# Moving the copy of V from ScalarE to VectorE, behind the ropes, and calling an early normalisation tail sooner

## The chip, the cores and the metric

The kernel runs on the 8 cores of one Trainium2 chip. Each core works alone on 2 of the 16 sequences; the cores share no data. The metric is the device time in microseconds of the slowest core. The cores form two dies (0 to 3, 4 to 7).

## What is computed

One transformer layer with the norm behind each branch, on x of 16 x 2048 x 1024:

```python
x = _layernorm(x + _L0_attn_ref(x, Wq, Wk, Wv, Wo))   # 16 heads of 64, rope, causal softmax
x = _layernorm(x + _L0_ffn_ref(x, w1, b1, w2, b2))    # binarized w1, w2; gelu; 4096 wide

def _L0_attn_ref(x, Wq, Wk, Wv, Wo):
    Q, K, V = (split_heads(jnp.einsum('bsd,od->bso', x, W)) for W in (Wq, Wk, Wv))
    Q = _apply_rope(Q, cos, sin); K = _apply_rope(K, cos, sin)
    probs = softmax(where(causal, Q @ K.T / 8, -inf))
    return jnp.einsum('bsd,od->bso', probs @ V, Wo)
```

## The kernel before

The kernel writes five instruction streams, one for each engine, from one program text; each engine runs its stream in the order of that text. A token stands for a semaphore value: `kb.op(engine, ..., waits=[...])` waits for the tokens named and returns its own. No planner chooses the order.

**Stages.** For each of the two sequences of a core: a projection stage (`for t in range(NT)`, 16 tiles of 128 tokens), a short stage that works out the bounds of the scores, and an attention stage. Then come the binarizing of both weights and the feed-forward part in 8 pieces of 512 tokens.

**Projection stage, tile t.** TensorE runs 16 matmuls each for Q (into psA's first half), K (psA's second half) and V (psB). ScalarE copies q (L284, `qc`) and k (L288, `kc`) to SBUF as bf16. TensorE transposes x of tile t+1 (L237, `emit_xtr`) into psA's second half. ScalarE copies v from psB (L294, `vev`), then the transposed x (L244, `emit_xfm`, into `x_fm`), which the matmuls of t+1 read. VectorE turns q by the rope in six operations (L311 to L321, `emit_rope`); ScalarE squares it (L327) and VectorE sums the squares by head (L331, `emit_norm`); then the same for k. At the end of the iteration `emit_tr(t-1)` transposes q of the tile before (L351) into psE, copied by VectorE (L358, `qev`), and k (L364) into psB, copied by ScalarE (L372, `kev`). GpSimd casts the loaded x (L229).

The waits around psB: the V matmuls of tile t wait for `vev(t-1)` and `kev(t-2)` (L260). The k transposes of tile t-1 write the same buffer and wait for `vev(t)`, since `emit_tr` is called with t-1:

```python
waits=[pv[("ropekf", s, tt)],
       pv.get(("vev", s, tt + 1)),
       pv.get(("kev", s, tt - 1))] if hp == 0 else ())
```

In TensorE's stream the order is: Q, K, V matmuls of t; x transposes of t+1; q and k transposes of t-1; Q, K, V matmuls of t+1. In ScalarE's: q, k and v copies, x_fm copy, Square of q, Square of k, k copy of t-1. In VectorE's: rope q, sum, rope k, sum, q copy of t-1.

**Attention stage.** `for Ts` runs over 4 groups of 512 queries, `for hp` over 8 pairs of heads, `for k` over nk = 4, 8, 12, 16 blocks of 128 keys. A key step has two score matmuls (L593; L604 adds the mask), two matmuls with v for the step before (L563) and two exponentials on ScalarE (L616). `kstep` rises by 2 in each step. Work that is due later is put into `queue`, and at the head of each step up to two entries are called whose due number `kstep` has reached, first in, first out. After the last key step of a pair three entries are put in: two that take the reciprocal of the sums by Ln and Exp on ScalarE (due 1 and 2 later), and `norm_tail` (due 7 later), in which VectorE splits the reciprocal into two bf16 rows (L658, L661), TensorE spreads them over 64 partitions (four matmuls, L669), VectorE copies (L680) and multiplies (L686, L695), and a DMA moves the odd head's half. After the last pair of a group `make_woln` puts in eight pieces of output projection (L482, L494) and layer norm, which wait for the last tail.

Of the kernel before, what the change touches and what calls it, by code (L numbers as in the profile page):

```python
# [83 lines left out]
def build_program(cfg):  # L84
    NSEQ, S, D, H, DK, FF, SUP = (cfg[k] for k in
                                  ("NSEQ", "S", "D", "H", "DK", "FF", "SUP"))
    NT = S // 128
# [63 lines left out]
    v_tm4 = v_tm.rearrange("p (t h c) -> p t h c", h=H, c=65)  # L151
# [37 lines left out]
    psB = nc.alloc_psum_tensor("psB", [128, 1024], F32).ap()  # L189
# [4 lines left out]
    kb = KB(nc)  # L194
    T, V, Sc, Sy, G = "tensor", "vector", "scalar", "sync", "gpsimd"

    def program():
        pv = {}
# [12 lines left out]
        t_vones = kb.op(V, lambda e: e.memset(v_tm4[:, :, :, 64:65], 1.0))  # L211
# [7 lines left out]
        for s in range(NSEQ):  # L219
# [29 lines left out]
            for t in range(NT):  # L249
# [12 lines left out]
                for wb, po, ww in ((wq_b, 0, w_q), (wk_b, 1024, w_k),  # L262
                                   (wv_b, None, w_v)):
                    mm = None
                    for half in range(2):
                        for dc in range(NDC):
                            def mmf(e, dc=dc, wb=wb, po=po, half=half):
# [7 lines left out]
                            mm = kb.op(T, mmf,  # L275
                                       waits=ww if (dc == 0 and half == 0)
                                       else ())
                    qkv_reg.append(mm)
                mm = qkv_reg[2]
# [5 lines left out]
                             waits=[qkv_reg[0], pv.get(("trq", s, t - 2)),  # L285
                                    pv.get(("qsq", s, t - 2))])
                pv[("qc", s, t)] = t_qc
                t_kc = kb.op(Sc, lambda e, kro=kro: e.copy(kro, psA[:, 1024:2048]),  # L288
                             waits=[qkv_reg[1], pv.get(("trk", s, t - 2)),
                                    pv.get(("ksq", s, t - 2))])  # L290
                pv[("kc", s, t)] = t_kc
                if t + 1 < NT:
                    emit_xtr(t + 1)
                t_vev = kb.op(Sc, lambda e: e.copy(  # L294
                    v_tm4[:, t, :, 0:64],
                    psB.rearrange("p (h c) -> p h c", c=64)),
                    waits=[mm, t_vones if (s == 0 and t == 0) else None])
                pv[("vev", s, t)] = t_vev
                if t + 1 < NT:
                    emit_xfm(t + 1)  # L300

                def emit_rope(buf, cast_tok):
# [41 lines left out]
                ksq, rnk = emit_norm(kn2[:, t * H:(t + 1) * H], kro)  # L344
                pv[("ksq", s, t)] = ksq
                pv[("kn2r", s, t)] = rnk
                def emit_tr(tt):
                    qro2, kro2 = qslots[tt % 2], kslots[tt % 2]
                    trq = None
                    for hp in range(NPAIR):  # L350
                        trq = kb.op(T, lambda e, hp=hp, qro2=qro2: e.matmul(  # L351
                            psE[:, hp * 128:(hp + 1) * 128],
                            qro2[:, hp * 128:(hp + 1) * 128], ident,
                            start=True, stop=True),
                            waits=[pv[("ropeqf", s, tt)],
                                   pv.get(("qev", s, tt - 1))] if hp == 0 else ())
                    pv[("trq", s, tt)] = trq
                    t_qev = kb.op(V, lambda e, tt=tt: e.tensor_copy(  # L358
                        q_fm.rearrange("p (hp q) -> p hp q", q=S)[:, :, tt * 128:(tt + 1) * 128],
                        psE.rearrange("p (hp q) -> p hp q", q=128)), waits=[trq])  # L360
                    pv[("qev", s, tt)] = t_qev
                    trk = None
                    for hp in range(NPAIR):
                        trk = kb.op(T, lambda e, hp=hp, kro2=kro2: e.matmul(  # L364
                            psB[:, hp * 128:(hp + 1) * 128],
                            kro2[:, hp * 128:(hp + 1) * 128], ident,
                            start=True, stop=True),
# [3 lines that stand above are left out]
                    pv[("trk", s, tt)] = trk  # L371
                    t_kev = kb.op(Sc, lambda e, tt=tt: e.copy(  # L372
                        k_fm.rearrange("p (hp q) -> p hp q", q=S)[:, :, tt * 128:(tt + 1) * 128],
                        psB.rearrange("p (hp q) -> p hp q", q=128)), waits=[trk])
                    pv[("kev", s, tt)] = t_kev
                if t > 0:
# [9 lines left out]
                waits=kn_all)  # L386
# [4 lines left out]
                       waits=[m2, pv[("kev", s, NT - 1)], t_ones])  # L391
# [4 lines left out]
                       waits=[m4])  # L396
# [4 lines left out]
                       waits=[m5, pv[("qc", s, NT - 1)], pv[("kc", s, NT - 1)]])  # L401
            m7 = kb.op(Sc, lambda e: e.copy(kmrow[0:1, 0:H], psA[0:1, 0:H]),
                       waits=[m6])
# [4 lines left out]
                       waits=[m8])  # L408
# [4 lines left out]
                waits=[m9] + [pv[("qn2r", s, t)] for t in range(NT)])  # L413
# [4 lines left out]
            for c2 in range(NC2):  # L418
# [6 lines left out]
                    waits=[mt1])  # L425
# [3 lines left out]
            for c2 in range(NC2):  # L429
# [6 lines left out]
                    waits=[me])  # L436
# [3 lines left out]
                    waits=[mf, t_ones])  # L440
# [7 lines left out]
                waits=[mg] + [pv[("kn2r", s, t2)] for t2 in range(NT)])  # L448
# [3 lines left out]
                        waits=[m11])  # L452
            m13 = kb.op(V, lambda e: e.tensor_scalar_mul(mbb2, mbb2, -SCALE),
                        waits=[m12])
# [87 lines left out]
            queue = []  # L542
            kstep = [0]
            for Ts in range(NSUPQ):
                q0 = Ts * QS * 128
                qw = QS * 128
                nk = Ts * QS + QS
                for hp in range(NPAIR):
                    h = 2 * hp + 1
# [80 lines left out]
                    if True:  # L630
# [78 lines left out]
                            pv[("aopair", hp)] = (aevE, t_ao)  # L709
                        queue.append((kstep[0] + 1, mk_rfn(0, pvm0)))  # L710
                        queue.append((kstep[0] + 2, mk_rfn(1, pvm1)))
                        queue.append((kstep[0] + 7, norm_tail))
                queue += [(kstep[0], fn) for fn in make_woln(Ts)]
            for _, go in queue:
                go()
# [357 lines left out]
```

How the kernel before makes its waits and increments, by code:

```python
    def _waits(self, waits):  # L48
        for tok in waits:
            if tok is None:
                continue
            if isinstance(tok, (list, tuple)) and tok and \
                    isinstance(tok[0], (list, tuple)):
                self._waits(tok)
                continue
            sem_name, val = tok
            if val > self.last_wait[sem_name]:
                self.eng[self.cur].wait_ge(self.sems[sem_name], val)
                self.last_wait[sem_name] = val
# [1 line left out]
    def op(self, engname, emit, waits=()):  # L61
        sem = {"tensor": "ct", "vector": "cv", "scalar": "cs",
               "gpsimd": "cg"}[engname]
        self.n[sem] += 1
        tok = (sem, self.n[sem])
        if self.cur == engname:
            self._waits(waits)
            emit(self.eng[engname]).then_inc(self.sems[sem], 1)
        return tok
# [1 line left out]
    def dma(self, engname, sem, out, in_, waits=()):  # L71
        self.n[sem] += 16
        tok = (sem, self.n[sem])
        if self.cur == engname:
            self._waits(waits)
            self.eng[engname].dma_start(out=out, in_=in_).then_inc(self.sems[sem], 16)
        return tok
```

## Time and profile before

| | us |
|---|---|
| median of the two runs | 3652.89 |
| the two runs | 3624.33, 3681.44 |
| the profiled execution, its own time | 3623.57 |
| its span, slowest core (3) | 3622.0 |
| spans of the eight cores | 3604.8 to 3622.0 |
| busy: TensorE, ScalarE, VectorE, GpSimd | 2531.8, 1502.6, 1007.3, 233.0 |

The projection stages run from about 70 to 296 us and from about 1119 to 1345 us. Times of day are us from the start of the span. Engines: PE is TensorE, PEld its weight loads, DVE VectorE, ACT ScalarE, POOL GpSimd. PEclk and "granted clock" are TensorE's clock as a share of 2.4 GHz. A name such as RB or RQ is a large SBUF buffer in which several of the tiles named above lie. A busy matmul group includes the tail of its last matmul, so starts are the better measure of its pace.

### The profile page before, as it was taken

Reading aid. Unit: us, or ns where it says so; the run is one execution under the profiler, and the core shown is the slowest. Engines: PE = TensorE matmul, PEld = TensorE weight load, DVE = VectorE, ACT = ScalarE, POOL = GpSimd, SP = SyncE. Lnnn points to the kernel's source line nnn. Section 1 sums busy time; section 2 is a strip of 40 time slices with the busy share of each in tenths; the row PEclk is TensorE's granted clock in tenths of the full one; section 3 lists DMA queues with packets and bytes.
Section 4 is the critical chain, followed back from the end, with each engine's and each line's share of the span. In section 5 each row is a group of like instructions: output and inputs, shape, how many; then the busy total and the mean of one; then the engine's idle time right before and its main releaser. Section 6 shows DMA issues by size and latency. Waiting matters only on the chain.

```text
span 3622.0 us, 33689 instructions; the slowest of 8 cores (3604.8 to 3622.0 us)
## 1 busy us (share of the span) xinstructions
PE 2531.8 (70%) x11026; PEld 1018.7 (28%) x11026; DVE 1007.3 (28%) x1392; ACT 1502.6 (41%) x2338; POOL 233.0 (6%) x375
## 2 busy tenths in 40 slices
PE   2996575777866977576858843119797797887976
PEld 1442121222213432121212212114343343433432
DVE  0664323222124653323131136210202202112022
ACT  0555273755842545363738826233213122122130
POOL 0000000000000000000000001111120110201101
PEclk9995666777877985667778765559898898998988
DMA  7100101000011110101010025343321322323212
GB/s 131 42 24 4 44 10 45 7 21 31 3 32 64 36 47 12 43 11 42 4 43 9 4 83 186 110 123 104 128 93 71 122 100 103 95 94 137 86 55 93
DMA packets 68825, 225.35 MB, mean 62 GB/s; under 512 B 12210, under 2 KB 16306, under 8 KB 67634
## 3 DMA queue, kind: packets, MB, share of 16 engines
q0 software_dynamic: 32960, 117.46, 11.0%
q1 hardware_dynamic: 35698, 105.74, 8.3%
q8 instruction: 95, 1.56, 0.2%
q14 instruction: 72, 0.59, 0.1%
HBM read 185.42 MB, written 41.94 MB: 63 GB/s over the span
## 4 chain that ended last, share of the span: by engine, by line
PE 53%; DVE 16%; ACT 12%; issue 10%; DMA 7%; another core or an unknown queue 1%; DVEq 1%; SPq 0%; POOL 0%; ACTq 0%; POOLq 0%
PE psA L593 7%; PE psB L896 6%; PE psA L928 6%; PE psE L896 6%; PE psB L563 5%; PE psE L563 5%; DMA RS<-xs 4%; PE psA L482 4%; PE psE L928 3%; PE psB L928 3%; ACT RB L616 3%; ACT RS L636 2%; DMA RW<-w 2%; ACT RB L327 2%; PE psA L604 2%
## 5 line engine op out<-in xcount | busy, mean ns | idle before, releaser
L616 ACT ACTIVATE RB<-psA,kn 128x512 bf16<-128x512 f32 (+3 forms) x1280 | 711.5, 626 | 296.9 <-PE psA L593 198.5
L593 PE MATMUL psA<-RQ 64*128 64x512 bf16 (+3 forms) x1280 | 371.7, 438 | 206.5 <-ACT RB L616 196.5
L482 PE MATMUL psA<-RW,RB 128*128 128x512 bf16 x512 | 186.7, 530 | 235.1 <-DVE RS L494 195.3
L896 PE MATMUL psB<-RW,RQ 128*128 128x512 bf16 x1024 | 266.2, 407 | 119.7 <-ACT RW L903 108.8
L947 DVE TENSOR_TENSOR RS<-psA,b2s 128x1024 f32<-128x1024 f32 x16 | 18.8, 1219 | 920.4 <-PE psE L928 920.4
L928 PE MATMUL psA<-RW 128*128 128x512 bf16 x1024 | 262.8, 379 | 7.4 <-ACT RW L903 7.4
L269 PE MATMUL psA<-RW,RB 128*128 128x512 bf16 x1024 | 230.6, 384 | 42.1 <-DMA RW<-woT 28.8
L563 PE MATMUL psE<-RB,RQ 128*65 128x512 bf16 (+3 forms) x640 | 241.0, 457 | 16.9 <-ACT RB L616 15.3
L896 PE MATMUL psE<-RW,RQ 128*128 128x512 bf16 x1024 | 250.1, 388 | 0.0
L563 PE MATMUL psB<-RB,RQ 128*65 128x512 bf16 (+3 forms) x640 | 239.9, 454 | 9.7 <-ACT RB L616 8.0
L593 PEld LDWEIGHTS psA<-RQ 64*128 64x128 bf16 x1280 | 88.3, 97 | 554.1 <-issue 540.3
L869 ACT CAST RW<-psA 128x1024 bf16<-128x1024 f32 x32 | 32.4, 1012 | 444.0 <-PE psA L864 444.0
L658 DVE CAST RS<-RS 1x1024 bf16<-1x1024 f32 x64 | 43.6, 681 | 607.8 <-ACT RS L642 607.8
L76 POOL DMA_DIRECT2D RW<-bw2s x256 | 137.5, 538 | 990.3 <-PE psA L928 966.4
L896 PEld LDWEIGHTS psB<-RW,RQ 128*128 128x128 bf16 x1024 | 103.9, 103 | 256.7 <-issue 150.3
L519 ACT ACTIVATE stat<-stat,epsb 128x1 f32<-128x1 f32 x32 | 9.4, 295 | 385.7 <-DVE RS L514 385.7
L482 PEld LDWEIGHTS psA<-RW,RB 128*128 128x128 bf16 x512 | 58.7, 123 | 359.8 <-issue 343.1
L928 PE MATMUL psE<-RW 128*128 128x512 bf16 x512 | 152.3, 379 | 0.0
L928 PE MATMUL psB<-RW 128*128 128x512 bf16 x512 | 152.3, 379 | 0.0
L903 ACT ACTIVATE RW<-psB,b1s 128x512 bf16<-128x512 f32 x128 | 88.0, 687 | 141.5 <-PE psB L896 136.1
L269 PEld LDWEIGHTS psA<-RW,RB 128*128 128x128 bf16 x1024 | 98.9, 99 | 163.7 <-issue 52.7
L798 PE MATMUL psB<-ident,RB 128*128 128x128 bf16 x128 | 16.2, 307 | 179.3 <-DVE RB L790 144.1
(142 smaller groups left out, 2902.2 us busy)
## 6 DMA issues: line engine op xcount, KB each, us to landing
RW<-bw2s POOLq DMA_DIRECT2D x256, 256.0 KB, 2.8
RS<-xs SPq DMA_DIRECT2D x64, 512.0 KB, 3.8
x2s<-RS SPq DMA_DIRECT2D x32, 512.0 KB, 2.9
RW<-w POOLq DMA_DIRECT2D x32, 512.0 KB, 4.9
RW<-w POOLq DMA_DIRECT2D x8, 2048.0 KB, 9.6
RS<-x2s SPq DMA_DIRECT2D x16, 512.0 KB, 5.8
bw2s<-RB POOLq DMA_DIRECT2D x32, 256.0 KB, 3.5
RW<-x2s SPq DMA_DIRECT2D x16, 512.0 KB, 7.3
```

Of the source, the lines that this page charges most:

```text
L76: self.eng[engname].dma_start(out=out, in_=in_).then_inc(self.sems[sem], 16)
L269: return e.matmul(pdst[:, half * 512:(half + 1) * 512], x_fm[:, dc * 128:(dc + 1) * 128], wb[:, dc * 1024 + half * 512: dc * 1024 + (half ...
L327: sq = kb.op(Sc, lambda e, ro=ro: e.activation(tmpX, ro, AF.Square, bias=mxc[:, 3:4]), waits=[pv.get(("tmpX_r",)), t_mxz])
L482: bank=bank: e.matmul(bank, attn_sup[:, hp * 512 + j * 128: hp * 512 + (j + 1) * 128], wo_b[:, hp * 1024 + piece * 512: hp * 1024 + (piece ...
L563: pvps=pvps: e.matmul(pvps[0:65, eh * 512 + coff:eh * 512 + qw], v_tm4[:, k, hh, :], pt_sb2[k % 2][:, eh * 512 + coff: eh * 512 + qw], sta ...
L593: coff=coff, qw=qw: e.matmul(psA[:, sl * 512 + coff:sl * 512 + qw], k_fm[e64:e64 + 64, hp * S + k * 128:hp * S + (k + 1) * 128], q_fm[e64: ...
L604: T, lambda e, sl=sl, coff=coff: e.matmul(psA[:, sl * 512 + coff: sl * 512 + coff + 128], ident, maskt, start=False, stop=True),
L616: k=k, hh=hh, qw=qw: e.activation(pt_sb2[k % 2][:, eh * 512 + coff: eh * 512 + qw], psA[:, sl * 512 + coff:sl * 512 + qw], AF.Exp, bias=mb ...
L636: pvps=pvps, qw=qw: e.activation(lrv, pvps[64:65, e2 * 512:e2 * 512 + qw], AF.Ln, scale=2.0 ** 40, bias=tinyb[0:1, :]),
L896: e.matmul(ps[:, q0:q1], bw1T[:, dc * FF + fc * 128: dc * FF + (fc + 1) * 128], x2_fm[:, dc * SUP + q0:dc * SUP + q1], start=(dc == 0), st ...
L903: ge[fc] = kb.op(Sc, lambda e, fc=fc, ps=ps: e.activation(h_fm[:, fc * SUP:(fc + 1) * SUP], ps[:, 0:SUP], AF.Gelu, bias=b1s[:, fc:fc + 1], ...
L928: f2 = kb.op(T, lambda e, c=c, j=j, half=half: e.matmul(tile_ps[j][:, half * 512:(half + 1) * 512], h_fm[:, c * SUP + j * 128:c * SUP + (j ...
```

## The change

The copy of v goes from ScalarE (`copy`) to VectorE (`tensor_copy`), with the same operands and waits, and from behind the x transposes to behind the sum of k's squares: in VectorE's stream it now stands after both ropes and both sums of tile t and before the q copy of t-1. In ScalarE's stream nothing stands between the k copy and the x_fm copy. `emit_tr` is not changed. And `norm_tail` gets due 5 in place of 7 where nk is 4 or 8, that is for the first two groups of queries.

```diff
                 if t + 1 < NT:
                     emit_xtr(t + 1)
-                t_vev = kb.op(Sc, lambda e: e.copy(
-                    v_tm4[:, t, :, 0:64],
-                    psB.rearrange("p (h c) -> p h c", c=64)),
-                    waits=[mm, t_vones if (s == 0 and t == 0) else None])
-                pv[("vev", s, t)] = t_vev
-                if t + 1 < NT:
                     emit_xfm(t + 1)
 
                 def emit_rope(buf, cast_tok):
...
                 ksq, rnk = emit_norm(kn2[:, t * H:(t + 1) * H], kro)
                 pv[("ksq", s, t)] = ksq
                 pv[("kn2r", s, t)] = rnk
+                t_vev = kb.op(V, lambda e: e.tensor_copy(
+                    v_tm4[:, t, :, 0:64],
+                    psB.rearrange("p (h c) -> p h c", c=64)),
+                    waits=[mm, t_vones if (s == 0 and t == 0) else None])
+                pv[("vev", s, t)] = t_vev
                 def emit_tr(tt):
...
                         queue.append((kstep[0] + 1, mk_rfn(0, pvm0)))
                         queue.append((kstep[0] + 2, mk_rfn(1, pvm1)))
-                        queue.append((kstep[0] + 7, norm_tail))
+                        queue.append((kstep[0] + (5 if nk <= 8 else 7),
+                                      norm_tail))
```

## Rows read from the trace of the kernel before

**Rows 1.** Busy us (instructions) per engine by stretch; PEclk, DMA share, GB/s last.

```profile
100.00:200.00 100.00, 90.42 (x529) 44.11 (x527) 64.12 (x112) 51.55 (x53) 7.63 (x7) 1.00 0.11 38
1200.00:1300.00 100.00, 90.67 (x535) 44.62 (x536) 63.32 (x111) 49.81 (x51) 8.11 (x8) 1.00 0.11 38
```

**Rows 2.** Waits, 100 to 278 us: engine, line <- releaser: total, times, longest.

```profile
ACT RB L327 <- DVE RB L321: 64.3, 14, 4.6
DVE qn L331 <- ACT RB L327: 31.1, 13, 2.4
```

**Rows 3.** Timeline, one tile: start, us, engine, line, operation, [idle before <-releaser].

```profile
158.19 3.61 PE L269 MATMUL psB<-RW,RB 128*128 128x512 bf16 x16 [0.62 <-ACT RQ L372]
...
161.64 0.61 PE L237 MATMUL psA<-ident,RB 128*128 128x128 bf16 x8
161.90 1.01 ACT L294 CAST RQ<-psB 128x1024 bf16<-128x1024 f32 x1 [2.02 <-PE psA L237]
...
162.81 1.02 ACT L244 CAST RB<-psA 128x1024 bf16<-128x1024 f32 x1
...
163.06 0.61 PE L364 MATMUL psB<-ident,RB 128*128 128x128 bf16 x8 [0.36 <-ACT RQ L294]
163.71 1.16 ACT L327 ACTIVATE RB<-RB,mxc 128x1024 bf16<-128x1024 bf16 x1
...
163.97 7.07 PE L269 MATMUL psA<-RW,RB 128*128 128x512 bf16 x32 [0.30 <-ACT RB L244]
164.97 1.22 DVE L331 TENSOR_REDUCE qn<-RB 128x16 f32<-128x1024 bf16 x1 [2.39 <-ACT RB L327]
...
169.46 1.15 ACT L327 ACTIVATE RB<-RB,mxc 128x1024 bf16<-128x1024 bf16 x1 [4.59 <-DVE RB L321]
...
170.71 1.22 DVE L331 TENSOR_REDUCE kn<-RB 128x16 f32<-128x1024 bf16 x1 [1.35 <-ACT RB L327]
...
171.85 1.21 DVE L358 CAST RQ<-psE 128x1024 bf16<-128x1024 f32 x1
```

**Rows 4.** Timeline, ends of the first stage: tiles 1, 2, 15, last k copy.

```profile
81.59 0.61 PE L237 MATMUL psA<-ident,RB 128*128 128x128 bf16 x8
...
96.66 3.61 PE L269 MATMUL psA<-RW,RB 128*128 128x512 bf16 x16 [0.31 <-ACT RB L244]
...
271.65 7.07 PE L269 MATMUL psA<-RW,RB 128*128 128x512 bf16 x32 [0.30 <-ACT RB L244]
...
295.39 1.01 ACT L372 CAST RQ<-psB 128x1024 bf16<-128x1024 f32 x1 [3.65 <-PE psB L364]
```

**Rows 5.** Timeline, 395 to 400 us: output projection, scores, exponential.

```profile
395.66 3.57 PE L482 MATMUL psA<-RW,RB 128*128 128x512 bf16 x8 [5.24 <-DMA RB<-RB]
...
399.16 0.60 PE L593 MATMUL psA<-RQ 64*128 64x512 bf16 x2
...
399.86 1.27 ACT L616 ACTIVATE RB<-psA,kn 128x512 bf16<-128x512 f32 x2 [10.92 <-PE psA L593]
```

**Rows 6.** Timeline: TensorE's first matmuls after long idle times.

```profile
69.58 8.73 PE L269 MATMUL psA<-RW,RB 128*128 128x512 bf16 x32 [28.77 <-DMA RW<-woT]
...
293.43 1.01 PE L351 MATMUL psE<-ident,RB 128*128 128x128 bf16 x8 [8.63 <-DVE RQ L358]
...
294.24 1.06 PE L364 MATMUL psB<-ident,RB 128*128 128x128 bf16 x8
...
1118.62 9.84 PE L269 MATMUL psA<-RW,RB 128*128 128x512 bf16 x32 [1.25 <-ACT RB L244]
```

**Rows 7.** Timeline, 455 to 461 us: one normalisation tail in the attention stage.

```profile
455.21 1.21 DVE L661 TENSOR_TENSOR RS<-RS 1x1024 bf16<-1x1024 f32 x1
...
456.69 0.61 PE L593 MATMUL psA<-RQ 64*128 64x512 bf16 x2
...
458.22 1.91 PE L669 MATMUL psE<-RS,onesr 1*64 1x512 bf16 x4
...
460.76 1.26 ACT L616 ACTIVATE RB<-psA,kn 128x512 bf16<-128x512 f32 x2 [2.11 <-PE psA L593]
```

## Prediction

> **What bounds the kernel now.** I read the busy time by stretch first. In the projection stage of both sequences (100 us of each in [rows 1]) TensorE is about 90% busy at a granted clock of 1.00, VectorE 63 to 64%, ScalarE about 50%. No engine is full, so a chain across engines must set the pace. The waits of that stage name it [rows 2]: the Square (L327) waits for the rope, and the head sums (L331) wait for the Square. The timeline of one tile then gives the period: the 32 matmuls of Q and K start at 163.97 us [rows 3], those of tile 2 started at 96.66 and those of tile 15 at 271.65 [rows 4]. That is 13 periods in 174.99 us, 13.46 us each. Inside a period VectorE runs rope, sum, rope, sum and the copy of q, and idles only for the two Squares; TensorE's gaps are short, 0.36 us before the k transposes and 0.30 us before the next Q matmuls [rows 3]. So the loop through VectorE and ScalarE sets the end of a tile, with TensorE some 1.5 us behind it. In the attention stage every engine has gaps.
>
> **The wait that moves.** The edit makes the copy of v, `vev(t)`, the last VectorE operation of tile t but one, behind both ropes and both sums. Two things wait for it. V matmuls of t+1 need psB free (L260). Earlier in TensorE's queue stand the k transposes of tile t-1, `emit_tr(t-1)`, which write psB and wait for `vev(t)` (L369); and behind them in that queue stands everything of tile t+1: Q, K and V matmuls and the next x transposes. Today `vev(t)` ends at 162.91 us, 1.27 us after the V matmuls have been issued [rows 3], so this costs almost nothing. After the edit nothing of tile t+1 can start until all VectorE work of tile t is done, while VectorE's own work on t+1 needs Q of t+1. The overlap of the two engines is gone.
>
> In this trace a blocked matmul does block those behind it. The first output-projection matmuls (L482) stood 5.24 us for a DMA, and the score matmuls that follow them in the program started only 3.50 us after them, at 399.16, when the eight were through; ScalarE, which waited for those scores and for nothing else, had been idle for 10.92 us [rows 5]. The Trainium skill's "TensorE: Matmul & The Clock Gate", section "Step-by-step: what each phase is for", has the same: only weight loads are pulled ahead, matmuls stay in program order. By it the serial sum below holds, and the rival of matmuls that pass each other would be impossible.
>
> **The new period, step by step.** From the end of `vev(t-1)` to the end of `vev(t)`:
> - to the first k transpose: 0.15 (162.91 to 163.06) [rows 3];
> - eight transposes at the lower clock: 0.81 (293.43 to 294.24) [rows 6];
> - 48 matmuls of Q, K, V at the upper clock: three times 3.45 (158.19 to 161.64) = 10.35 [rows 3];
> - surcharge of the lower clock: 2.0, explained below;
> - eight x transposes and their end: 0.61 + 0.10 = 0.71; then the copy x_fm starts [rows 3];
> - from that copy to the Square of q, which stands behind it in ScalarE's queue: 0.90; to its sum 1.26; from there over rope k to the Square of k 4.49; to its sum 1.25; to the next VectorE operation 1.14: together 9.04 [rows 3];
> - `vev` itself on VectorE: no such row. Nearest is the copy of q out of psE (L358), 1.22 us for the same 128x1024 f32 to bf16 [rows 3]. On ScalarE the v copy took 1.01 [rows 3]; between the two I take VectorE's own row. A dearer one, because its target has steps of 65, would have to be 0.2 us dearer to move the result by 6 us.
>
> The sum is 0.15 + 0.81 + 10.35 + 2.0 + 0.71 + 9.04 + 1.22 = 24.28 us against 13.46: +10.82 per tile. Rope q of tile t is hidden in it: it starts once Q is out, some 7 us before the Square of q is let through by the x_fm copy. What ScalarE saves (1.01 us a tile, and x_fm lets go earlier) is inside this chain and buys nothing more.
>
> **The clock.** In the new period TensorE idles from its last transposes of one tile to `vev`'s end, about 10 us. The last tile of today shows what such a gap does: after 8.63 us idle the eight transposes took 1.01 us, where they take 0.61 inside the stage; that is the lower level, 1.2 GHz, after 2.4 GHz [rows 6]. How long it lasts shows at the heads of both sequences: 32 matmuls took 8.73 us after 28.77 us idle, and 9.84 us in the second sequence (at 1118.62), against 7.07 us in the middle [rows 3, 6]. The surcharge is 1.66 or 2.77, mean 2.2; part of the low stretch is spent on the transposes already counted, so 2.0. The same page of the Trainium skill, section "Why this matters for your kernels", warns that idle gaps between matmul bursts drop the clock to half; the trace agrees with its 1.01 us. By the page alone the surcharge would also not be nothing.
>
> **Both ends of the stage.** Tile 1: the x transposes started at 81.59 [rows 4], so x_fm can start at 82.30, and `vev(0)` starts 9.04 later, at 91.34, ending at 92.56. The V matmuls of tile 1 wait for it (92.71), the next x transposes follow at 96.16, and 0.71 + 9.04 + 1.22 later, at 107.13, `vev(1)` ends; Q of tile 2 starts at 108.09 instead of 96.66: +11.4. Then 13 periods: +140.7. Tile 15 has no x_fm copy in the way: K out at 9.17 us after its Q start, Square of q at 10.07, `vev(15)` ends at 19.43, then k transposes, copy (1.01), k transposes again, and the last k copy starts at 22.9 instead of 23.74 (271.65 to 295.39) [rows 4]: -0.8. One sequence: 11.4 + 140.7 - 0.8 = 151.3; two: 302.6 us.
>
> **The earlier tail.** With due 5 `norm_tail` is called one key step earlier, in the third step of the next head pair, for 32 of the 64 pairs. Its four matmuls (L669) take 1.91 us on TensorE wherever they stand; today ScalarE then idles 2.11 us [rows 7]. Moved, they would wait for the subtraction (L661), which ends at 456.42, and TensorE reaches the third step at 456.69 [rows 7]: nothing to wait for, with a margin of 0.27 us. So the same 1.91 us delays the third step in place of the fourth. I take 0. The bounds: if the margin turns negative, a wait of about 0.6 us in 32 cases, +19 us; if the idle time went away altogether, 32 x 2.11 = -68 us. The output projection behind the tail comes one step earlier with its waits unchanged: 0, give or take 2 us.
>
> **Sum.** The profiled execution took 3623.57 us; +302.6 gives 3926 us. That is 8.4% over it, and 7.5% over the median of the runs shown (3652.89), which lies 0.8% above the profiled one.
>
> **Rivals.**
> (a) Not slower: TensorE would not be held, because the matmuls of t+1 pass the blocked transposes. Then the loop through VectorE loses 0.46 us (x_fm at 162.35 instead of 162.81) and gains 1.14 for the copy: +0.68 for some 30 tiles, +20 us, 3644 us. It decides only if `vev(t)` comes before TensorE reaches the k transposes, and by the sum it comes 10 us after. Against it stands [rows 5]. 4%.
> (b) The clock doesn't fall: 2.0 + 0.40 less in 26 periods, -62 us, 3864 us. For it: bursts of matmuls of over 10 us in each period. Against: the 1.01 us after 8.63 us idle [rows 6]. 13%.
> (c) The clock stays low through the whole burst: 48 matmuls at the 0.427 us that eight in 3.57 us show [rows 5] are 20.5 us, 10.15 over the fast ones, plus 0.40 for the x transposes: 8.55 more than in my sum, +222 us, 4148 us. Against: at both heads it rose within the first 32 matmuls [rows 4, 6]. For it: the two heads differ by 1.1 us, so the time of the rise isn't fixed. 5%.
> (d) The tail gives its whole 68 us back: 3858 us. 3%.
> (e) Faster by over 2%: no row gives it; (a) and (d) together end at 3576, 1.3% under. 1%.
>
> **Numbers.** My forecast holds 74%. The range: 3855 takes in (b) and (d) at the low end. At the high end the dearer of the two surcharges (2.77) adds 20 us, a negative margin of the tails 19 us, and the runs shown spread by 57 us, part of which belongs in: 3985. About 2% is what a measurement of this kernel can tell from no change. Faster 1%, same 4%, slower 95%.
>
> **What would show it.** In the profile after: periods of about 24 us between Q matmuls; the k transposes (L364's successor) with some 10 us idle, released by VectorE's v copy; rope q released by the q copy; VectorE idle some 6 us before rope q and 5 us before the first sum; TensorE near 50% busy in the stage with a granted clock under 1.00; the k copy never late; the attention stage as long as before. I am wrong if the period is near 14 us (the queue isn't held), near 22 us (clock) or near 33 us (clock low throughout), or if attention changes by over 20 us.

## The result, and the profile after

The changed kernel takes 3920.12 us (median), the kernel before 3661.92 us beside it on the same chip. The ratio is 1.0789, 95% interval 1.0735 to 1.0843: slower by 7.9%. The forecast was 3926 us. Some executions of either kernel, more of them of before here, are lengthened by a lower clock on one die and are left out of this ratio, of those below and of the times given for one or two executions, so the ratio is larger than that of the medians. The profiled execution of after took 3920.88 us (before: 3623.57), +297.3 us, with a span of 3919.3 us on core 1.

The timeline of after, TensorE, at the four stage borders: start in us from the start of the span, duration, engine, line, operation, tiles, idle time before and its releaser. The first and third line are the first Q matmuls of the two sequences, the other two the first scores.

```profile
75.59 1.87 PE L269 MATMUL psA<-RW,RB 128*128 128x512 bf16 x4 [25.18 <-DMA RW<-woT]
...
461.97 0.61 PE L592 MATMUL psA<-RQ 64*128 64x512 bf16 x2 [2.33 <-DVE kn L452]
...
1270.47 1.87 PE L269 MATMUL psA<-RW,RB 128*128 128x512 bf16 x4 [1.25 <-ACT RB L244]
...
1657.11 0.61 PE L592 MATMUL psA<-RQ 64*128 64x512 bf16 x2 [2.55 <-DVE kn L452]
```

The first Q matmuls of before are in [rows 6] (69.58 and 1118.62). Its first scores of both sequences and its last scores, from its timeline:

```profile
306.87 0.61 PE L593 MATMUL psA<-RQ 64*128 64x512 bf16 x2 [2.33 <-DVE kn L453]
...
1357.19 0.61 PE L593 MATMUL psA<-RQ 64*128 64x512 bf16 x2 [2.28 <-DVE kn L453]
...
2088.22 0.21 PE L593 MATMUL psA<-RQ 64*128 64x128 bf16 x1 [0.46 <-ACT RB L616]
```

The last scores of after start at 2387.03. Subtraction gives a ledger of the span, for the slowest core of each (core 3 before, core 1 after):

| stretch | before, us | after, us | difference |
|---|---|---|---|
| up to the first Q matmul | 69.6 | 75.6 | +6.0 |
| projection stage 1, with the bounds | 237.3 | 386.4 | +149.1 |
| attention stage 1 | 811.8 | 808.5 | -3.3 |
| projection stage 2, with the bounds | 238.6 | 386.6 | +148.1 |
| attention stage 2, to the last scores | 731.0 | 729.9 | -1.1 |
| the rest | 1533.8 | 1532.3 | -1.5 |

The two projection stages carry 297.2 of the 297.3 us. The +6.0 us of the head is the load of the weights, which is not part of the edit: in the kernels below the first Q matmul starts anywhere from 67.6 to 76.5 us on the slowest core. Taken as medians over the eight cores, the two projection stages grew by 147.0 and 148.1 us, so the ledger does not hang on the choice of core.

The busy time by stretch of after (us, then for each engine busy us and instructions; granted clock, DMA share and GB/s last), where before has TensorE at 90% and a granted clock of 1.00 [rows 1]:

```profile
core 1: us, PE busy (x) PEld busy (x) DVE busy (x) ACT busy (x) POOL busy (x), PEclk, DMA share, GB/s
100.00:200.00 100.00, 59.83 (x296) 28.75 (x295) 40.88 (x68) 24.97 (x24) 4.16 (x4) 0.78 0.06 21
1300.00:1400.00 100.00, 56.66 (x291) 27.68 (x288) 40.47 (x66) 26.79 (x26) 5.01 (x5) 0.80 0.07 27
```

No engine is busy even two thirds of the time. TensorE does about 56% of its former instructions in 100 us (296 for 529), as 13.46 us of period over 24 would have it. The waits of after between 108 and 440 us (engine, line waited at, releaser: total us, times, longest):

```profile
PE psB L363 <- DVE RQ L341: 140.6, 14, 10.1
DVE RB L305 <- ACT RB L284: 91.2, 14, 7.0
DVE qn L325 <- ACT RB L321: 73.9, 15, 5.2
ACT RB L321 <- DVE RB L315: 64.3, 14, 4.6
```

The first line was not there before: the k transposes wait for the v copy, 10.0 us in each tile. In the second, VectorE waits 6.5 us for the q copy before rope q; in the third, 5.2 us for the Square of q. The last one is the wait of [rows 2], the same 64.3 us 14 times. So TensorE waits for VectorE once in a tile, and VectorE then waits for what TensorE could not start: the engines take turns.

The timeline of after for one period, in which L341 is the v copy, L363 and L350 the k and q transposes, L305 rope q, L321 the Squares, L325 the sums, L244 the x_fm copy:

```profile
210.85 1.22 DVE L341 CAST RQ<-psB 128x1024 bf16<-128x1024 f32 x1
...
212.21 1.01 PE L363 MATMUL psB<-ident,RB 128*128 128x128 bf16 x8 [10.05 <-DVE RQ L341]
213.01 8.74 PE L269 MATMUL psA<-RW,RB 128*128 128x512 bf16 x32
...
219.63 0.43 DVE L305 TENSOR_TENSOR RB<-RB,rope 128x512 bf16<-128x512 bf16 x1 [6.44 <-ACT RB L284]
...
221.59 3.62 PE L269 MATMUL psB<-RW,RB 128*128 128x512 bf16 x16
225.04 0.61 PE L237 MATMUL psA<-ident,RB 128*128 128x128 bf16 x8
...
225.74 1.01 ACT L244 CAST RB<-psA 128x1024 bf16<-128x1024 f32 x1 [2.83 <-PE psE L350]
226.65 1.15 ACT L321 ACTIVATE RB<-RB,mxc 128x1024 bf16<-128x1024 bf16 x1
227.91 1.22 DVE L325 TENSOR_REDUCE qn<-RB 128x16 f32<-128x1024 bf16 x1 [5.21 <-ACT RB L321]
...
232.40 1.15 ACT L321 ACTIVATE RB<-RB,mxc 128x1024 bf16<-128x1024 bf16 x1 [4.59 <-DVE RB L315]
233.64 1.22 DVE L325 TENSOR_REDUCE kn<-RB 128x16 f32<-128x1024 bf16 x1 [1.34 <-ACT RB L321]
234.78 1.22 DVE L341 CAST RQ<-psB 128x1024 bf16<-128x1024 f32 x1
236.14 1.01 PE L363 MATMUL psB<-ident,RB 128*128 128x128 bf16 x8 [10.04 <-DVE RQ L341]
```

From one v copy's start to the next are 23.93 us; in [rows 3] the period was 13.46. Between 212.21 and 226 TensorE and ScalarE work for this tile, between 226.65 and 236.00 the Squares, the sums, rope k and the copy run while TensorE has nothing it may start. The psB that the v copy reads was full at 225.04, 9.7 us before VectorE came to it.

### The profile page after: what moved, and what is told of

It is laid out like the page before. It is cut to its first block, busy times and chain, and to the rows that moved or that the text cites. A ratio compares the mean times of both kernels' runs of the same rounds, so it can differ in the third digit from the quotient of the medians.

```text
span 3919.3 us, 33656 instructions; the slowest of 8 cores (3899.5 to 3919.3 us)
## 1 busy us (share of the span) xinstructions
PE 2577.3 (66%) x11026; PEld 1043.7 (27%) x11026; DVE 1045.8 (27%) x1424; ACT 1482.0 (38%) x2306; POOL 231.8 (6%) x375
## 4 chain that ended last, share of the span: by engine, by line
PE 57%; DVE 15%; ACT 10%; issue 9%; DMA 6%; another core or an unknown queue 1%; SPq 1%; DVEq 0%; POOL 0%; ACTq 0%; POOLq 0%
PE psA L269 7%; PE psA L592 7%; PE psB L896 6%; PE psA L928 6%; PE psE L896 5%; PE psB L562 4%; PE psE L562 4%; DMA RS<-xs 3%; PE psA L481 3%; PE psE L928 3%; PE psB L928 3%; ACT RB L615 3%; PE psB L269 3%; ACT RS L635 2%; DMA RW<-w 2%
## 5 line engine op out<-in xcount | busy, mean ns | idle before, releaser
L481 PE MATMUL psA<-RW,RB 128*128 128x512 bf16 x512 | 181.9, 519 | 236.4 <-DVE RS L493 197.6
L269 PE MATMUL psA<-RW,RB 128*128 128x512 bf16 x1024 | 278.1, 439 | 28.9 <-DMA RW<-woT 25.2
L363 PE MATMUL psB<-ident,RB 128*128 128x128 bf16 x256 | 32.4, 306 | 295.0 <-DVE RQ L341 294.8
L269 PEld LDWEIGHTS psA<-RW,RB 128*128 128x128 bf16 x1024 | 113.1, 112 | 181.9 <-issue 98.4
L481 PEld LDWEIGHTS psA<-RW,RB 128*128 128x128 bf16 x512 | 58.1, 121 | 358.5 <-issue 339.5
```

The lines of the kernel that those rows point to most:

```text
L269: return e.matmul(pdst[:, half * 512:(half + 1) * 512], x_fm[:, dc * 128:(dc + 1) * 128], wb[:, dc * 1024 + half * 512: dc * 1024 + (half ...
L363: trk = kb.op(T, lambda e, hp=hp, kro2=kro2: e.matmul(psB[:, hp * 128:(hp + 1) * 128], kro2[:, hp * 128:(hp + 1) * 128], ident, start=True ...
L481: bank=bank: e.matmul(bank, attn_sup[:, hp * 512 + j * 128: hp * 512 + (j + 1) * 128], wo_b[:, hp * 1024 + piece * 512: hp * 1024 + (piece ...
```

## The experiments

**Theory.** The place of the copy in VectorE's order holds psB, the blocked k transposes hold TensorE's queue, and the loss is a serial round through three engines, plus a lower clock of TensorE. **Rivals.** The copy on VectorE is dear in itself (the engine, not the place); the early tail has a share; the matmuls are not held by the transposes in front but by something else that came with the edit; the clock explains a large part.

### One part of the edit at a time

The tail's due number alone:

```diff
-                        queue.append((kstep[0] + 7, norm_tail))
+                        queue.append((kstep[0] + (5 if nk <= 8 else 7),
+                                      norm_tail))
```

> The kernel before with due 5 in place of 7 for the first two groups of queries, nothing else. Theory: the four spreading matmuls take 1.9 us on TensorE wherever they stand, so the time is that of the kernel before, ratio 1.000 within 0.3%, and the two attention stages last as before (811.8 us from the first scores to the first Q matmul of sequence 2, 731.0 us from first to last scores there), give or take 3 us each. Rival 1, the idle time of 2.11 us behind each tail goes away: -68 us, ratio 0.981. Rival 2, TensorE gets to the tail before VectorE has the two rows: up to +19 us, ratio 1.005.

Measured: 3624.58 us, ratio 0.9976 (0.9963 to 0.9988). That lies within the 0.3% expected; taken at its word it is 0.24% faster, some 9 us. The timeline of this kernel around the second tail of group 0 (that of its second pair of heads) shows that the idle time did not go away but moved:

```profile
328.88 1.91 PE L669 MATMUL psB<-RS,onesr 1*64 1x512 bf16 x4
...
331.44 0.84 ACT L616 ACTIVATE RB<-psA,kn 128x256 bf16<-128x256 f32 x2 [2.30 <-PE psA L604]
...
332.64 0.63 ACT L616 ACTIVATE RB<-psA,kn 128x128 bf16<-128x128 f32 x2 [0.36 <-PE psA L604]
```

ScalarE idles 2.30 us one key step earlier, and 0.36 us where before has this at the same step:

```profile
331.79 0.63 ACT L616 ACTIVATE RB<-psA,kn 128x128 bf16<-128x128 f32 x2 [2.19 <-PE psA L604]
```

The stage times do not show the 9 us. On the slowest core the first attention stage took 812.2 us (811.8 before) and the second 728.5 (731.0 before); the medians of the eight cores are 810.2 and 728.5, against 811.2 and 727.9. Inside the first stage something did move. Counted from the first scores to the start of VectorE's part of a tail, the eighth tail starts at 78.0 us in both; the ninth, behind the hand-over to group 1, at 146.4 us in place of 147.6; the sixteenth at 255.6 in place of 258.4. The last, the 32nd, starts at 735.9 in place of 736.0, so by the end of the stage this gain is gone again on that core. In group 1 the granted clock was 0.72 over the eight pairs in place of 0.65. In that group one tail did wait for the subtraction, as the bound at the dear end had it, for 0.23 us. Where the 9 us of the ratio come from was not found.

The copy alone, behind the ropes on VectorE, with due 7:

```diff
-                t_vev = kb.op(Sc, lambda e: e.copy(
...
                 pv[("kn2r", s, t)] = rnk
+                t_vev = kb.op(V, lambda e: e.tensor_copy(
```

> The changed kernel with due 7 again: the late copy on VectorE alone. Theory: all of the loss is here, ratio 1.079 as for the whole change, within 0.4% (the tail's share was a ratio of 0.998). If the two parts worked on each other, the ratio would lie outside 1.075 to 1.085. Period of a tile 23.94 us.

Measured: 3921.89 and 3927.21 us, against 3627.99 for the kernel before on that chip: 1.082 by hand, with no interval, inside the 1.075 to 1.085 outside of which the two parts would have worked on each other. The k transposes idle 10.04 us for the v copy, as in after. The copy's move is the whole loss, as far as two executions can tell.

### The engine against the place

The same late place, but on ScalarE, with due 7:

```diff
-                t_vev = kb.op(V, lambda e: e.tensor_copy(
+                t_vev = kb.op(Sc, lambda e: e.copy(
```

> The copy of v stays on ScalarE but stands late, behind the Square of k and ahead of the k copy (due 7). Theory, it is the place and not the engine: the chain runs over the Square of k straight into the copy, 1.05 + 1.01 us after the Square's start instead of 1.25 + 1.14 + 1.22, so the period is 23.94 - 1.55 = 22.4 us, TensorE idles some 8.5 us before each group of k transposes, and the time is about 3870 us. Rival, VectorE is the wrong engine for a copy out of PSUM (its load or its slower copy is what costs): with the copy back on ScalarE the period is about 13.5 us and the time about 3630 us.

Measured: 3872.60 us, one execution. The timeline of this kernel, TensorE:

```profile
195.89 1.01 PE L363 MATMUL psB<-ident,RB 128*128 128x128 bf16 x8 [8.49 <-ACT RQ L341]
...
204.53 3.62 PE L269 MATMUL psB<-RW,RB 128*128 128x512 bf16 x16
...
217.53 1.01 PE L363 MATMUL psB<-ident,RB 128*128 128x128 bf16 x8 [8.49 <-ACT RQ L341]
...
227.29 3.62 PE L269 MATMUL psB<-RW,RB 128*128 128x512 bf16 x16
...
240.29 1.01 PE L363 MATMUL psB<-ident,RB 128*128 128x128 bf16 x8 [8.49 <-ACT RQ L341]
```

Two periods take turns, 21.64 and 22.76 us; 13 of them took 288.85 us, 22.22 each, where 22.4 was expected and where after has 23.99. The copy stands only behind the Square of k here, no longer behind its sum, so the k transposes idle 8.49 us in place of 10.05, and they do so in every tile. The rest of the difference to after, and the whole of that between the two periods, is the clock: behind the same 8.49 us of idle time, from the start of the k transposes to that of the V matmuls went 8.64 us (195.89 to 204.53) in one tile and 9.76 (217.53 to 227.29) in the next, where after has 9.38. With the copy back on its old engine some 240 of the 290 us of loss remain.

VectorE again, but behind rope q and before the first sum, with due 7:

```diff
-                t_vev = kb.op(Sc, lambda e: e.copy(
...
+                t_vev = kb.op(V, lambda e: e.tensor_copy(
...
                 qsq, rnq = emit_norm(qn2[:, t * H:(t + 1) * H], qro)
```

> The copy of v goes to VectorE as in the change, but stands between rope q and the sum of q's squares, where VectorE idles 2.39 us today (due 7). Theory: no wait of TensorE grows beyond its slack, x_fm and with it the Square of q come 0.46 us sooner, so the period is 13.0 us against 13.46 and the time is 13 us less than before, ratio 0.996. Rival, the engine is what costs: the 1.22 us of the copy are added to VectorE's loop, period 14.2 to 14.7 us, +20 to +35 us, ratio 1.006 to 1.010.

Measured: 3618.49 us, ratio 0.9936 (0.9887 to 0.9985). The two projection stages of the profiled execution are 7.3 and 7.4 us shorter than before, together 0.4%, near the 13 us expected and inside the interval. The timeline of this kernel, where L333 is the copy:

```profile
205.41 1.22 DVE L333 CAST RQ<-psB 128x1024 bf16<-128x1024 f32 x1
...
206.78 0.61 PE L363 MATMUL psB<-ident,RB 128*128 128x128 bf16 x8 [1.14 <-DVE RQ L333]
207.22 7.07 PE L269 MATMUL psA<-RW,RB 128*128 128x512 bf16 x32
...
219.80 0.61 PE L363 MATMUL psB<-ident,RB 128*128 128x128 bf16 x8 [1.16 <-DVE RQ L333]
```

A period of 13.02 us. The same instruction of 1.22 us on the same engine gains some 0.4 to 0.6% or costs 8% of the kernel's time, by where it stands in VectorE's order. In this place it fills time in which VectorE waits for the Square of q: 0.82 us of that wait are left, of the 2.39 in [rows 3]. The rival of the dear engine falls.

### The clock

The late copy with due 7, and 40 matmuls that nothing reads put before the blocked k transposes, so that TensorE has work in the gap:

```diff
                     pv[("qev", s, tt)] = t_qev
+                    for fi in range(40 if tt < NT - 2 else 0):
+                        kb.op(T, lambda e: e.matmul(
+                            psA[:, 0:512], ident, wq_b[:, 0:512],
+                            start=True, stop=True),
+                            waits=[pv[("qc", s, tt + 1)]] if fi == 0 else ())
```

> The changed kernel's late copy on VectorE (due 7), plus 40 matmuls of 128x512 that nobody reads (into psA's first half, free by then), ahead of the k transposes in 28 of the 32 tiles: extra work, 8.6 us in a gap of 10.05 us, no effect on the outputs. Theory, the clock falls because of the idle time: with the gap filled the 32 matmuls of Q and K take 7.07 us again instead of 8.72 and the transposes 0.61 instead of 1.01, the period is 21.9 us against 23.94, and the time is about 53 us under the changed kernel's, 3867 us. Rival, the surcharge belongs to the head of each tile whatever went before: period 23.9 us, 3920 us. If the fillers run at the lower clock themselves they take 17 us and the period is over 29 us.

Measured: 3879.39 us, one execution. The busy time of 100 us and the timeline of this kernel, TensorE (L362 is the unused work):

```profile
100.00:200.00 100.00, 92.39 (x508) 45.05 (x516) 46.48 (x74) 28.69 (x28) 5.21 (x5) 1.00 0.09 27
```

```profile
210.74 8.58 PE L362 MATMUL psA<-RW,ident 128*128 128x512 bf16 x39
...
220.74 0.61 PE L368 MATMUL psB<-ident,RB 128*128 128x128 bf16 x8 [1.41 <-DVE RQ L341]
```

With the gap filled the granted clock is 1.00, the 32 matmuls of Q and K take 7.07 us again, and the period is 21.91 us, 2.0 us shorter than with nothing in the gap. The projection stage took 357.3 us in place of 386.4. More work made it 29 us shorter. The whole time is 12 us over what was expected: this execution's first attention stage (818.5 us) and its rest (1539.7) were 10.0 and 7.4 us longer than after's, and the filler touches neither. Due 7 in place of 5 may be some 4 us of it; the first attention stage of the other kernels with due 7 lay between 810.6 and 816.5 us on their slowest cores, for a reason that was not looked into. Of the 10.5 us that a period lost, then, 2.0 are the clock and 8.5 the serial round.

### Whether TensorE's queue holds the matmuls

If it is the blocked transposes that hold back the V matmuls and all behind, they may be put where their wait is over. The late copy with due 7, but TensorE's program order in a tile is now Q, K, transposes of t-1, V; the transposes then need only the v copy of t-1:

```diff
-                               pv.get(("vev", s, tt + 1)),
+                               pv.get(("vev", s, tt)),
...
+                        pv[("kc", s, t)] = t_kc
+                        if t > 0:
+                            emit_tr(t - 1)
+                            ww = [pv[("kev", s, t - 1)]]
```

> The copy of v stays on VectorE and at its late place (due 7), but TensorE's program is reordered: q and k transposes of tile t-1 stand between the K and the V matmuls of tile t, wait for the copy of v of tile t-1, and the V matmuls wait for the k copy of t-1. So Q and K of the next tile are no longer queued behind the blocked transposes. Theory, what costs is what stands behind the waiting instruction in TensorE's queue: from the end of the v copy, k transposes 0.76, k copy 1.1, V matmuls and x transposes 3.45 + 0.71, then 0.90 + 1.26 + 4.49 + 1.25 + 1.14 + 1.22: period about 16.4 us, at the upper clock, and about 3705 us. Rival, the late copy itself (VectorE's load, or psB held longer) is what costs: period 21 to 24 us, 3840 to 3920 us.

Measured: 3748.71 us in one execution, 44 us over the expectation. With the v copy as late as in after and on the same engine, 170 us of the loss are gone, so the queue did hold the matmuls. But the period was not 16.4 us in all tiles: 14 of them took 250.49 us, 17.89 each. The timeline of this kernel, TensorE (L253 and L266 are the transposes, L313 the projections):

```profile
139.75 7.07 PE L313 MATMUL psA<-RW,RB 128*128 128x512 bf16 x32 [1.25 <-ACT RB L244]
146.65 0.61 PE L253 MATMUL psE<-ident,RB 128*128 128x128 bf16 x8
149.29 0.61 PE L266 MATMUL psB<-ident,RB 128*128 128x128 bf16 x8 [2.03 <-DVE RQ L375]
151.14 6.40 PE L313 MATMUL psB<-RW,RB 128*128 128x512 bf16 x16 [1.25 <-ACT RQ L274]
```

```profile
311.80 3.61 PE L313 MATMUL psB<-RW,RB 128*128 128x512 bf16 x16 [1.25 <-ACT RQ L274]
```

The same 16 matmuls of V take 6.40 us in one tile, most of them at the lower level of TensorE's clock, and 3.61 in another, at the upper. Before those of 6.40 us lie 4.3 us in which TensorE runs 16 short transposes (1.22 us) and idles 3.3, no gap being over 2.03 us. Before those of 3.61 us the picture is almost the same, with gaps of 1.73 and 1.25 us, so what stands in one tile does not settle it. The granted clock of 100 to 200 us was 0.86.

To test this, seven unused matmuls between the q and the k transposes, nothing else changed:

```diff
+                for fi in range(7 if tt < NT - 1 else 0):
+                    kb.op(T, lambda e: e.matmul(
+                        psA[:, 0:512], ident, wq_b[:, 0:512],
+                        start=True, stop=True),
+                        waits=[pv[("qc", s, tt + 1)]] if fi == 0 else ())
                 trk = None
```

> The reordered kernel (q and k transposes between K and V matmuls) with 7 matmuls of 128x512 that nobody reads between its q and its k transposes, 1.5 us of extra work in a gap of 1.73 us, no effect on the outputs. In the reordered kernel the 16 V matmuls took 3.6 us in some tiles and 4.9 to 6.5 us in others, behind 1.73 and 1.25 us of idle time. Theory, TensorE's clock fell there for lack of work around the transposes, though no single gap was over 1.75 us: with the filler all V groups take 3.6 us, the period is 16.4 us instead of 17.9 and the time about 3706 us instead of 3749. Rival, the slow V groups have another cause (the transposes themselves, or the other cores): period 17.9 us, 3749 us.

Measured: 3713.98 us, one execution, 35 us less for added work. The busy time and the timeline of this kernel:

```profile
100.00:200.00 100.00, 82.48 (x475) 40.17 (x474) 58.25 (x96) 37.30 (x38) 7.28 (x7) 1.00 0.10 32
```

```profile
207.74 1.67 PE L265 MATMUL psA<-RW,ident 128*128 128x512 bf16 x7 [0.17 <-ACT RB L302]
...
211.15 3.61 PE L318 MATMUL psB<-RW,RB 128*128 128x512 bf16 x16 [1.25 <-ACT RQ L279]
```

The period is 16.41 us (once 16.70) and V takes 3.61 us each time. The miss was the clock, and the rest of the sum for e6 held.

### What bounds the kernel before

The prediction named the loop rope, Square, sum, in which one buffer (`tmpX`) serves both Squares. From the kernel before, with a buffer for each Square, both sums behind both ropes, and the q and k transposes of t-1 called behind rope q:

```diff
-                        tmpX, ro, AF.Square, bias=mxc[:, 3:4]),
+                        sq2[i], ro, AF.Square, bias=mxc[:, 3:4]),
...
+                if t > 0:
+                    emit_tr(t - 1)
+                qsq = emit_sq(0, qro, rqf)
...
+                ksq = emit_sq(1, kro, rkf)
```

> From the kernel before: the copy of v where it was, on ScalarE; the squares of q and k go to two buffers of their own instead of the rope's, so that VectorE runs rope q, rope k and both sums without waiting for ScalarE in between, and the transposes of t-1 with their copies stand behind rope q, ahead of the Squares. Theory, the loop through VectorE and the Squares set the pace of the stage before; without it TensorE sets it: 10.35 us of Q, K, V, then 2.33 us to the next Q matmuls, period 12.7 us against 13.46, 20 us less than before, ratio 0.994. If something else held the period: 13.4 us or more, ratio 1.000.

Measured: 3599.89 us, ratio 0.9903 (0.9874 to 0.9933). The timeline of this kernel:

```profile
197.07 7.07 PE L300 MATMUL psA<-RW,RB 128*128 128x512 bf16 x32 [0.31 <-ACT RB L245]
...
200.02 1.22 DVE L365 TENSOR_REDUCE qn<-RS 128x16 f32<-128x1024 bf16 x1
...
201.45 1.22 DVE L365 TENSOR_REDUCE kn<-RS 128x16 f32<-128x1024 bf16 x1 [0.21 <-ACT RS L358]
...
209.76 1.45 PE L300 MATMUL psA<-RW,RB 128*128 128x512 bf16 x6 [0.31 <-ACT RB L245]
```

The sums now wait 0 and 0.21 us, where they waited 2.39 and 1.35 in [rows 3]. The period is 12.69 us and TensorE 94.7% busy: it is now the bound. The gain is larger than the 20 us expected, which are the shorter periods (0.77 us, 26 times); the two stages are 14.3 and 16.8 us shorter, so 11 us more lie at their ends. The edit has three parts (the second buffer, both sums behind both ropes, the earlier transposes), and what each gives was not taken apart.

In that kernel the copy of v on VectorE, between rope q and the q copy:

```diff
-                t_vev = kb.op(Sc, lambda e: e.copy(
...
+                t_vev = kb.op(V, lambda e: e.tensor_copy(
...
                 if t > 0:
                     emit_tr(t - 1)
```

> As the one with the squares apart, and the copy of v on VectorE between rope q and the q copy of t-1. Theory: TensorE's gap between the V matmuls and the next Q matmuls shrinks from 2.33 to 2.1 us, since x_fm is no longer behind the v copy in ScalarE's queue; period 12.4 us, 28 us less than before, ratio 0.992. If VectorE is held up (rope q late, so the copy late): period 13 us or more, no better than the copy early alone.

Measured: 3595.88 us, ratio 0.9915 (0.9884 to 0.9946), a period of 12.45 us. By the intervals it can't be told from the kernel without this step; its period is 0.24 us shorter, that is 7 us in all.

And with due 5 for the tails of the first two groups besides:

```diff
-                        queue.append((kstep[0] + 7, norm_tail))
+                        queue.append((kstep[0] + (5 if nk <= 8 else 7), norm_tail))
```

> The kernel with the squares apart and the copy of v early on VectorE, and due 5 for the tails of the first two groups. Theory: both gains add, period 12.45 us in the projection stage and some 8 us less in the attention stages: ratio 0.989 against before, about 3588 us. If the tail's 0.24% was only a difference between executions, the ratio is that without it, 0.9915.

Measured: 3595.08 us, ratio 0.9887 (0.9854 to 0.9920), 1.1% under the kernel before, with both parts of the change in it: the v copy on VectorE, though in another place, and the early tail. The ratio is the one expected, but the time is 7 us over the expected 3588, and against the kernel without the early tail, on the same chip, the median fell by 0.8 us only (3595.88 to 3595.08); the rival value of 0.9915 lies in the interval too. The stages show a little more: as medians of the eight cores the two attention stages took 809.5 and 728.7 us, against 812.6 and 729.6. So the three kernels with the squares apart can't be told from each other by their times.

## Why the prediction was right

**The mechanism** held as forecast: `vev` late, psB held, the k transposes blocked, everything behind them in TensorE's queue blocked with them. Shown by the 10.05 us idle with its releaser, and by the kernel with another program order, which has the same late copy and 170 us less. The Trainium skill, "TensorE: Matmul & The Clock Gate", section "Step-by-step: what each phase is for", has matmuls in program order; the trace agrees, with 0 matmuls of t+1 ahead of the 10.05 us wait.

**The period, term by term** (predicted, then measured in the fence of one period above):

| step | predicted, us | measured, us |
|---|---|---|
| end of `vev` to the k transposes | 0.15 | 0.14 |
| eight transposes, lower clock | 0.81 | 0.80 |
| Q, K, V and the clock's surcharge | 10.35 + 2.0 | 12.03 |
| x transposes to x_fm | 0.71 | 0.70 |
| x_fm to Square q, sum, Square k, sum, `vev` | 9.04 | 9.04 |
| `vev` on VectorE | 1.22 | 1.22 |
| sum | 24.28 | 23.93 |

The rows of before for waits and durations carried over to the hundredth. The copy of v, for which there was no row, costs what the q copy does, its target's steps of 65 elements notwithstanding.

**The clock.** The one mis-sized term of the period. 12.03 less 10.35 is 1.68, not 2.0: the 32 matmuls took 8.74 us in the middle of the stage and the V matmuls were at the upper level again. The mean of two heads (1.66 and 2.77) was too high for a periodic gap; its cheaper end was right. That 2.0 came so near is partly luck: in the kernel with the late copy on ScalarE, whose gap is only 1.5 us shorter, the surcharge was 0.9 us in one tile and 2.1 in the next (8.64 and 9.76 less 0.80 and 6.90), and no row of before tells which a gap will bring. 13 periods took 311.92 us (116.21 to 428.13), 23.99 each, against 24.28: 3.8 us less per sequence. That the clock is a term of its own, and of this size, is shown by the filled gap: 2.0 us of period, which is the 1.68 and the 0.40 of the transposes. The rival in which the clock does not fall thus has its price confirmed (62 us forecast; 29.1 us in one stage's 386.4, some 58 in both). Rival (c) took 0.427 us for a matmul at the lower level from eight in 3.57 us; by starts, [rows 5] give 3.50 / 8 = 0.44, which would only have made it dearer. And the sign "near 50% busy" did not follow from the prediction's own sum: 0.81 + 12.35 + two groups of transposes of 0.61 are 14.4 of 24.28 us, 59%, and measured were 57 to 60%.

**The ends of the stage.** Tile 2 came 40.62 us behind the first Q, in place of 27.08: +13.5 us, where +11.4 was forecast. The V matmuls of tile 1 took 5.30 us, at the lower clock for part, and no surcharge had been counted there. From tile 15's Q to the last k copy took 22.61 us against the 22.9 forecast and 23.74 before. With the 0.3 us that the bounds took less, one stage is 13.5 + 136.9 - 1.1 - 0.3 = +149.0, the ledger's +149.1, for 151.3 forecast. Two errors of 2.1 and -3.8 us partly cancelled.

**The tail** was taken as 0. Its own kernel measured -9 us by the ratio, the attention stages of after were 3.3 and 1.1 us shorter on the slowest core, and on top of the fastest kernels it brought under 1 us of time: between 0 and -9, inside the bounds (+19 to -68) and of no weight for the sign. The reasoning, that the same 1.91 us delay the third step in place of the fourth, is what the trace shows (2.30 us idle at one step for 2.19 at the next). What it left out is the hand-over between groups, which comes 1.2 us sooner once and 1.1 the next time in a sequence (that the earlier output projection does this is likely, but was not tested alone), and the clock's share in group 1, which stays unexplained.

**The total.** 302.6 forecast for both stages, 297.2 measured; the head's +6.0, attention's -4.4 and the rest's -1.5 cancel, by chance. The base was 3623.57 us, 0.8% under the median of the runs shown, and the median of after, 3920.12, is that of its profiled execution to 0.8 us, so taking the sum against the profiled execution's time was right.

**Where an expectation missed** by most, it was in e6, by the clock: 17.89 us of period for 16.4. The forecast of that experiment took for safe what has no long gap. Smaller misses are the filled gap (12 us over), the squares apart (some 10 us more gain than expected) and the last kernel (7 us over).

## What to carry to other kernels

Before an operation that empties a PSUM buffer is moved, list who writes that buffer next and what stands behind that writer in its engine's queue; if the copy now ends after the engine gets there, the period can become the sum of both engines' work, as it did here, and the price can be added up from the old trace (302.6 us for a measured 297.2). The engine of the copy mattered little here (0.2 us), its place all: in front of a wait of its new engine it gained 0.4 to 0.6%, at the end of that engine's work it lost 8%. And when a chain sets the pace, look for a single buffer that ties it together: a second one for the squares, with the sums behind both ropes and the transposes called earlier, brought 1.0%, the best move of the copy alone 0.6% (their intervals overlap).

## What the runs showed of the hardware

- TensorE's clock fell again and again in a stage that had no idle gap over 2.03 us between its first matmuls and its last V matmuls. Between two groups of 128x512 matmuls lay 4.3 us with 16 transposes of 128 columns and two short waits, and the next 16 matmuls took up to 6.5 us for 3.61. It did not fall alike in every tile: from the ninth of the first stage on they took 4.9 and 3.61 us in turn, behind the same waits of 1.73 and 1.25 us. Seven unused 128x512 matmuls (1.67 us) in between held it at the upper level in all tiles, and the kernel ran 35 us faster. The Trainium skill, "TensorE: Matmul & The Clock Gate", section "Why this matters for your kernels", warns of idle gaps between bursts of matmuls; here the clock fell all the same, so a look at the longest gap alone does not settle it. Whether the short transposes or the two waits made it fall was not taken apart.
- The low stretch at the head of a burst varies: the matmuls of Q and K took 8.70 to 8.74 us in after's first stage from its seventh tile on (9.35 in its third, less from tile to tile) and 8.48 to 9.99 at the heads of the stages on the slowest cores of the twelve kernels, against 7.07 at the upper level.
- The due number of the tail, which moves four short matmuls by one key step, changed the granted clock of the attention's group 1. From the ninth to the sixteenth tail it was 0.71 to 0.72 and this took 108.5 to 109.9 us in the three kernels with due 5, on all eight cores and in both sequences; in the nine kernels with due 7 it was 0.64 to 0.70 and took 109.5 to 111.7 us. The matmuls are the same in number and size. So it is no chance of one execution; why it is so was not found.
